# Sixteen-head attention: one GpSimd product with 1/sum repeated along the row, for two products by a per-row scalar

**Profile.** How to read it: one execution, slowest core, us unless ns; L and a number is a source line. 1 busy time by engine, 2 the same in 40 slices (tenths; PEclk the granted TensorE clock), 3 DMA queues, 4 the chain that set the end, 5 groups by cost and what they waited for, 6 DMA issues and landing times.

```text
span 1752.5 us, 37390 instructions
## 1 busy us (share of the span) xinstructions
PE 1626.4 (93%) x13251; PEld 1458.4 (83%) x13251; DVE 1294.3 (74%) x2766; ACT 1179.8 (67%) x2896; POOL 1093.6 (62%) x1261
## 2 busy tenths in 40 slices
PE   4888998999999999999999789999999999989997
PEld 2557878888888888888888779999888889989997
DVE  3767768989898888888888745556788778864442
ACT  2545657777787777787777655556676667666663
POOL 1555667888888888888888622333555568842223
PEclk7999999999999999999999899999999999999999
DMA  8213310000000000000000011111122112221111
GB/s 306 61 49 86 88 42 11 11 10 11 11 7 6 11 10 11 11 11 11 10 11 10 1 32 30 31 31 32 48 57 58 45 27 46 47 52 37 37 49 48
DMA packets 110973, 65.93 MB, mean 38 GB/s; under 512 B 81530, under 2 KB 92788, under 8 KB 110788
## 3 DMA queue, kind: packets, MB, share of 16 engines
q1 hardware_dynamic: 110788, 63.54, 13.3%
HBM read 59.06 MB, written 4.46 MB: 36 GB/s over the span
## 4 chain that ended last, share of the span: by engine, by line
PE 64%; DVE 13%; issue 8%; POOL 6%; ACT 2%; DMA 0%; DVEq 0%; POOLq 0%; SPq 0%; ACTq 0%
PE bank L289 14%; PE bank L290 13%; PE bank L291 13%; POOL prob L1083 5%; PE s_banks L289 4%; PE bank L1105 4%; DVE ptlo L1120 4%; PE s_banks L290 4%; PE s_banks L291 4%; PE s_banks L1028 4%; PE bank L1131 3%; DVE of L1157 2%; PE bank L417 2%; DVE xn L376 2%; DVE oThi L1161 1%
## 5 line engine op out<-in xcount | busy, mean ns | idle before, releaser
L1083 POOL TENSOR_SCALAR prob<-prob,rinv 128x256 f32<-128x256 f32 x508 | 465.8, 935 | 117.0 <-DVE rinv L1064 117.0
L1055 ACT ACTIVATE prob<-s_banks,nmax 128x256 f32<-128x256 f32 x512 | 236.6, 475 | 17.4 <-DVE nmax L1045 17.4
L289 PE MATMUL bank<-WBhi,hl 128*128 128x256 f32 x768 | 219.0, 285 | 6.2 <-DVE upd L647 5.3
L290 PE MATMUL bank<-WBlo,hh 128*128 128x256 f32 x768 | 217.7, 283 | 0.0
L291 PE MATMUL bank<-WBhi,hh 128*128 128x256 f32 x768 | 215.5, 281 | 0.0
L1115 ACT ACTIVATE pthi<-bank 128x512 fp32r<-128x512 f32 x256 | 139.2, 596 | 100.9 <-PE bank L1105 98.8
L1045 DVE TENSOR_REDUCE nmax<-s_banks 128x4 f32<-128x1024 f32 x128 | 156.0, 1219 | 62.6 <-issue 61.9
L610 ACT ACTIVATE hh<-bank,vecs 128x512 fp32r<-128x512 f32 x120 | 82.9, 691 | 155.7 <-PE bank L291 155.7
L430 ACT ACTIVATE nThi<-bank,mod 128x256 fp32r<-128x256 f32 x192 | 110.5, 575 | 104.9 <-issue 75.7
L289 PE MATMUL bank<-aThi,WAlo 128*128 128x256 f32 x576 | 175.4, 304 | 0.6 <-DVE aTlo L438 0.2
L1120 DVE TENSOR_TENSOR ptlo<-bank,pthi 128x512 fp32r<-128x512 f32 x256 | 164.9, 686 | 4.0
(11 more groups left out here) (185 smaller groups left out, 5546.5 us busy)
## 6 DMA issues: line engine op xcount, KB each, us to landing
gates<-gate_scratch SPq DMA_DIRECT2D x96, 256.0 KB, 3.6
agate<-gate_scratch SPq DMA_DIRECT2D x32, 256.0 KB, 3.6
stage<-in_L_cond_W SPq DMA_DIRECT2D x64, 64.0 KB, 2.3
out<-x SPq DMA_DIRECT2D x16, 256.0 KB, 2.2
adaw<-in_L_cond_Wc SPq DMA_DIRECT2D x1, 3072.0 KB, 17.7
stage<-in_L_cond_W_qkv SPq DMA_DIRECT2D x8, 384.0 KB, 3.4
x<-in_x SPq DMA_DIRECT2D x1, 2560.0 KB, 16.6
stage<-in_L_cond_ff_w SPq DMA_DIRECT2D x32, 64.0 KB, 2.2
```

Source lines behind the costliest of these rows:

```text
L289: pe.matmul(dst, lhs[1], rhs[0], start=start, stop=False, skip_group_check=True)
L290: pe.matmul(dst, lhs[0], rhs[1], start=False, stop=False, skip_group_check=True)
L1055: last = act.activation(prob[h % 4][:, q, :], SB_[h % 2][:, q * SEQ:(q + 1) * SEQ], ACT.Exp, bias=of_head(nmax, h)[:, q:q + 1], accum_out= ...
L1083: last = pool.tensor_scalar(prob[h % 4][:, q, :], prob[h % 4][:, q, :], of_head(rinv, h)[:, q:q + 1], None, ALU.mult)
```

**Timings so far.**

| What | Number |
|---|---|
| Time, median of 3 runs | 1752.8 us |
| Span of the profiled execution (its own time) | 1752.5 us |
| TensorE matmul busy | 1626.4 us (93%) |
| VectorE busy | 1294.3 us (74%) |
| ScalarE busy | 1179.8 us (67%) |
| GpSimd busy | 1093.6 us (62%) |
| First and last start of GpSimd's weighing products | 256.1 and 998.8 us |
| Share of the chain that ended last in those products | 5% |

**Task.**

```python
def _attention(x, W_qkv, W_out, b_out):          # HEADS, DH = 16, 64; INNER = 1024
    qkv = x @ W_qkv
    q, k, v = jnp.split(qkv, 3, axis=-1)
    q = q.reshape(Bq, Tq, HEADS, DH)             # Tq = 256; k and v alike
    scale = DH ** (-0.5)
    attn = jnp.einsum('bqhd,bkhd->bhqk', q, k) * scale
    attn = jax.nn.softmax(attn, axis=-1)
    out = jnp.einsum('bhqk,bkhd->bqhd', attn, v).reshape(Bq, Tq, INNER)
    return out @ W_out + b_out
```

**Patch.** GpSimd no longer goes over a head's two row tiles with a product of 256 columns each by one value per partition. One product with two tensor operands covers the head's 512 columns; its second operand is `rinv`, read with a step of zero along the 256 columns of a row tile. The wait ahead of it, the semaphore behind it and ScalarE's share stay.

```diff
         def prob_weigh(pool, h):
 
             pool.wait_ge(rinv_ready, h - h % 2 + 2)
-            for q in range(TPB):
-                last = pool.tensor_scalar(prob[h % 4][:, q, :], prob[h % 4][:, q, :], of_head(rinv, h)[:, q:q + 1], None, ALU.mult)
-            last.then_inc(prob_ready, 1)
+            scale = of_head(rinv, h).unsqueeze(2).to_broadcast([P, TPB, SEQ])
+            pool.tensor_tensor(prob[h % 4][:, :, :], prob[h % 4][:, :, :], scale, ALU.mult).then_inc(prob_ready, 1)
```

**Outcome.** Change in run time: -0.15%.

The kernel after takes 1748.54 us (median of 20 runs, 1743.99 to 1752.14) against 1750.99 us before (20 runs). The ratio is 0.9985, with a 95% interval of 0.9978 to 0.9992: about 2.5 us faster where 16 us were forecast. The profiled execution after took 1746.3 us with a span of 1744.5 us, so it is one of the faster ones; the 8 us between the two profiled spans overstate the change.

What follows compares the result with a forecast made beforehand. TensorE was taken to set the pace, its matmuls busy for 690.9 of 740 us in the sixteen-head stretch. Gains of 1.2 + 14 us, with a few us either way, made about 16 us: 1737 us, range 1722 to 1752 us.

Steps and rivals of the forecast that it cites:

- the shorter product: GpSimd's weighing in the sixteen-head stretch: 0.58 us saved a head, 1.16 us a pair.
- TensorE's waits for GpSimd: Matmuls in the sixteen-head stretch waiting for GpSimd's weighing: 19 waits, 21.0 us in all, most expected to go.
- the sum: Gain on TensorE's waits for GpSimd: 1.2 + 14 us, about 16 us in all, giving 1737 us.
- a few us either way: Allowance of a few us for what earlier transposes bring to VectorE and ScalarE.
- The size of the product: GpSimd's new product over 512 columns: estimated at 1.29 us a head, against two products of 935 ns.
- GpSimd's busy time: GpSimd's weighing over 254 heads: about 147 us less busy time, little of it on the path.
- the longest: TensorE's first wait for GpSimd, 6.4 us, taken as the first turn: gives back about 1.2 us.
- the others: TensorE's other 18 waits for GpSimd, averaging 0.8 us: most of their 14.6 us should go, counted as 14 us.
- VectorE would be next: In the sixteen-head stretch VectorE, busy for 88% of it, becomes the next to hold TensorE.

**Why the prediction was wrong.**

The prediction was that the shorter product takes 1.16 us a pair off GpSimd, that TensorE's waits for GpSimd, 21.0 us, mostly go, and that the time falls by 16 us to 1737 us. The time fell by 2.5 us to 1748.5 us (ratio 0.9985, 0.9978 to 0.9992). A turn, below, is the work on one pair of heads, eight to a sequence; `ptlo` is VectorE's part of the split of a turn's transposes, which the next turn's transposes wait for.

**The main cause.** The new product holds up a VectorE step that the next transposes wait for. In the third of each eight turns the second head's product starts 0.04 us ahead of VectorE's cast of the attention output (`of` to `oThi`), and the cast takes 1.16 us instead of 0.29 us. VectorE enters the fourth turn late, and that turn grows from 5.65 to 6.03 us, while four other turns together lose 0.49 us. With GpSimd's layer-norm power moved behind the second product, so that the cast no longer meets it, the same kernel took 1736.4 us (0.9935 of the kernel before) and the fourth turn 5.31 us. Two changes that move no step out of its place agree: with each product cut in two pieces, so that the cast started 0.11 us ahead of the second head's, the cast took 0.29 us, the fourth turn 5.32 us and the kernel 0.9948 of the time before; with the product over 8 columns of each row tile the cast took 0.29 us and the fourth turn 5.31 us. The same move of the power in the kernel with the two products by a scalar gave 1.0015; there it puts a product beside a cast that was free of one (0.55 us instead of 0.29 us).

**What the sum left out.** This is the step that failed: beside a few us either way, the sum had no term for VectorE, and it treated VectorE's durations as fixed. But the cast alone took between 0.29 and 0.63 us before and up to 1.17 us after, depending on what GpSimd ran beside it. The Trainium skill, page "SBUF — State Buffer", section "SBUF: two separate sides", says that VectorE and GpSimd share a pair of ports, that whichever starts first holds it for its whole instruction, and that a VectorE instruction in a mode that uses both ports is fully held up meanwhile. For the two-operand product the trace agrees: the cast ends 0.15 us behind the product in the third turn, the fifth and the sixth, with 1.00, 0.20 and 0.42 us of the product left at its start. For the product by a scalar it does not: with VectorE's row maxima shortened in the kernel before, a cast that started 0.39 us into such a product took 0.29 us and ended 0.25 us ahead of the product's end. That the cast uses both ports is not shown by a run; it is argued from these times.

The same effect seems to make much of the gain that was really to be had. With the collision gone a sequence took 45.74 us, 0.82 us less than before, and 0.34 us of that lay in the fourth turn, which fell to 5.31 us. In the kernel with two products the cast of that turn took 0.45 us and the two layer-norm steps ahead of it 1.08 us, against 0.30 and 0.73 us; the first of the two steps took 0.67 to 0.76 us there instead of 0.41 us and ended 0.15 us behind a GpSimd subtraction. No run changed these steps alone.

**The size of the product.** It was taken as 1.29 us, from a two-operand product of the same size, and measured 1.042 us. GpSimd's busy time fell by 201.5 us, where 147 us were forecast. This step was off to the safe side in GpSimd's time. Yet how long the first product runs also sets where the second meets the cast: with 1.29 us for the first, the second would by estimate have begun some 0.2 us behind the cast's start (0.25 us later than 0.04 us ahead of it), and the two would have met otherwise.

**TensorE's waits for GpSimd.** They went as forecast, from 21.0 to 5.5 us, but the sum took them as gain one for one: 1.2 us for the longest and 14 us for the others. The longest, 6.4 us, was read as the first turn's. It lies in the last sequence, where GpSimd waits for VectorE and does the norms of the next block between the two heads of a pair, and it shortened by 0.8 us, by one head's product. Fifteen of the others, 10.0 us, lie at the end of the fifth turn, 0.67 us each. That turn became only 0.15 us shorter, 2.3 us over 15 sequences, because `ptlo` comes right behind: in the kernel before, the weighing was done 6.00 us into that turn and `ptlo` 5.72 us; after, 4.29 and 5.76 us, with the transposes at 5.91 us. The last three, 4.6 us, lie in the first sequence. The prediction said that VectorE would be next, but did not measure how close it was. One turn's timeline would have shown the 0.28 us between the two.

**Close to the forecast, by another way.** The kernel without the collision runs at 1736.4 us, near the 1737 us forecast, but that is chance: the kernel before took 1749.6 us beside it, not the 1752.8 us that the forecast started from, and by the ratio the gain is 11 us, not 16. The forecast put all of its gain on TensorE's waits for GpSimd, and the fifteen in the fifth turn gave 2.3 us where nearly all of their 10 us were counted. With GpSimd weighing 8 columns of each row tile, nearly none, the time was 1734.9 us: this is about the most that a faster product can give in this order of steps.

**Where the rest stays open.** From VectorE's first row maxima (250.87 us before, 249.96 us after) to the start of the last turn's transposes (1002.22 and 999.45 us) the stretch became 1.85 us shorter in the two profiled executions, which is of the size of the measured 2.5 us. The first transposes come 1.53 us earlier in it and the 14 middle sequences take 1.41 us less, but the first sequence takes 0.84 us more and the last 0.25 us. In the first sequence TensorE's granted clock was 0.50, the lower of its two levels (1.2 GHz), from 264 to 266 us in the kernel after, behind 1.35 us of waiting for `ptlo`; that turn took 7.36 us, against 5.87 us with the power moved, where the granted clock was 1.00. Each of these is a single execution, and whether the change brings this on stays open.

**What to carry to other kernels.**

When work on GpSimd changes its length or its place, look up in the timeline which VectorE steps from one SBUF tile to another it will run beside, and whether such a step lies on the path to the next wait: here a product that began 0.04 us ahead of a cast cost VectorE 0.87 us. A wait in the list is worth at most the distance to the next arrival; read both arrivals from one turn's timeline before putting the wait into a sum. If a shorter step brings nothing, exchange two steps of the engine that it runs on before giving it up: here that brought 0.5% with the same work.

**What the runs showed of the hardware.**

GpSimd's two-operand product with one operand repeated along the row took 1.042 us for 512 columns, and 0.617 us for 256. Two-operand steps without that repetition took 1.27 to 1.30 us for 512 columns (additions) and 0.74 us for 256 (a subtraction). Over 16 columns the repeated form took 0.216 us, so a column costs an estimated 1.67 ns ((1042 - 216) / 496). The product by one scalar per partition took 0.935 us for 256 columns, more than the two-operand form. The Trainium skill, page "GPSIMD Engine Reference", section "3.1 Elementwise — side-by-side cycle accounting", gives 2.6 cycles an element for a two-input `tensor_tensor`; at the 1.2 GHz that it uses, an estimate of 1.11 us for 512 columns without the start. The additions at 1.27 to 1.30 us leave room for a start beside this; the product with a repeated value, 1.042 us with its start, is below it.

Every cast that started while a two-operand weighing product ran, with over 0.05 us of it to go, ended 0.145 to 0.153 us behind that product's end, in the kernel after and in the three kernels made from it with the power moved, the maxima shortened or the product in two pieces; the longest took 1.17 us. Beside the product by a scalar it depended on where the cast met it. A cast that started within 0.05 us of its beginning took either 0.30 or some 0.6 us. One that started 0.2 to 0.3 us into its 0.93 us ended 0.30 us ahead of its end; 0.33 to 0.39 us in, it took 0.29 us as if alone; 0.55 to 0.71 us in, it ended 0.15 us behind the end. The longest took 0.63 us. With products of 0.216 us no cast took more than 0.296 us.
